# Differential attention over sixteen heads of eight: from stacked bf16 splits to fp32 row tiles of four heads

### What does this kernel compute?

```python
def _L1_cond_ref(x, w, weight, bias, affine_w, affine_b):
    styles = w @ (affine_w * gain).T + affine_b
    ...
    y = y * dcoefs[:, None, :]
    return jnp.clip(y + bias, -CLAMP, CLAMP)

def _L1_attn_ref(x, Wq, bq, Wk, bk, Wv, bv, Wp, bp, ...):
    q = (x @ Wq.T + bq).reshape(Bb, Nn, H, hd).transpose(0, 2, 1, 3)
    k = (x @ Wk.T + bk).reshape(Bb, Nn, H, hd).transpose(0, 2, 1, 3)
    v = (x @ Wv.T + bv).reshape(Bb, Nn, H, hd).transpose(0, 2, 1, 3)
    ...
    a1 = jax.nn.softmax(jnp.einsum('bhnd,bhmd->bhnm', q1, k1) * scale, axis=-1)
    x1 = jnp.einsum('bhnm,bhmd->bhnd', a1, v1).transpose(0, 2, 1, 3).reshape(Bb, Nn, C // 2)
    a2 = jax.nn.softmax(jnp.einsum('bhnd,bhmd->bhnm', q2, k2) * scale, axis=-1)
    x2 = jnp.einsum('bhnm,bhmd->bhnd', a2, v2).transpose(0, 2, 1, 3).reshape(Bb, Nn, C // 2)
    return jnp.concatenate([x1 - lv * x2, x2], axis=-1) @ Wp.T + bp
```

### What does the change do?

Queries and keys stay in fp32. Padded copies of the weights (`pads`) put the 8 channels of each of four heads at rows 0, 32, 64 and 96 of one projection, one projection for each group of four heads. Both passes of scores multiply 8 or 9 rows of a head, four heads in the four row groups of TensorE, each into its own PSUM bank. The maxima are written by VectorE into the ninth place of a cleared, wide tile, turned by TensorE, copied by ScalarE and added to the query tile by GpSimd; the ninth row of the keys is 1 by its bias. The bf16 splits, the stacks, their clears and all hops through DRAM are gone; the biases are loaded by eight small DMAs. PSUM is used in three rotating slots of two banks for both passes and the turns. Sixteen units are run with the group outermost in the first pass.

```diff
-        q_st = at(5 * TOK, 8 * TOK).bitcast(BF16)
-        k_st = at(13 * TOK, 8 * TOK).bitcast(BF16)
+        GROUPS = H // 4
+        k_aug = [at((5 + g) * TOK, TOK) for g in range(GROUPS)]
+        q_aug = [at((9 + g) * TOK, TOK) for g in range(GROUPS)]
+        wide = [at((13 + i) * TOK, TOK) for i in range(2)]
+        max_rows = [at((15 + i) * TOK, TOK) for i in range(2)]
+        pads = [at(20 * TOK + i * GROUPS * P, GROUPS * P) for i in range(2)]
...
+        def pool_bias_rows(pool):
+
+            pool.memset(bias_rows[0], 0.0).then_inc(sem("bias_rows_set"), 1)
+            pool.memset(bias_rows[1], 1.0).then_inc(sem("bias_rows_set"), 1)
+
+        def sync_biases(sp):
+
+            sp.wait_ge(sem("bias_rows_set"), 2)
+            for i, name in enumerate(("aqb", "akb")):
+                c = COLS[4, name][0]
+                src = packs[4][:, c:c + 1].rearrange("(d g r) o -> r d g o", d=HD, r=4)
+                for r in range(4):
+                    sp.dma_start(bias_rows[i][32 * r:32 * r + HD, :].unsqueeze(2), src[r],
+                                 allow_slow_non_contiguous=True).then_inc(sem("load_biases"), 16)
...
-        def pool_clear_stacks(pool):
+        def pool_pads(pool):
+
+            pool.wait_ge(sem("z_product"), 2)
+            for i in range(2):
+                pool.memset(pads[i], 0.0).then_inc(sem("pads_cleared"), 1)
+            pool.wait_ge(sem("load4"), 16)
+            for i, name in enumerate(("aq", "ak")):
+                pool.wait_ge(sem("pads_cleared"), i + 1)
+                pool.tensor_copy(pads[i].rearrange("p (g r c) -> p g r c", g=GROUPS, r=4)[:, :, :, 0:HD],
+                                 w(name).rearrange("p (d g r) -> p g r d", d=HD, r=4)).then_inc(sem("pads_ready"), 1)
+
+        def pool_diff(pool):
             pool.wait_ge(*prepared("x1_ready"))
             pool.memset(v9, 1.0).then_inc(sem("cleared"), 1)
             pool.wait_ge(sem("ln_centred"), 6)
-            pool.memset(q_st, 0.0).then_inc(sem("cleared"), 1)
-            pool.memset(k_st, 0.0).then_inc(sem("cleared"), 1)
-            pool.wait_ge(sem("cleared"), 5)
-            pool.memset(k_st[MAX_ROW:MAX_ROW + 32], 1.0).then_inc(sem("cleared"), 1)
-
...
+            for i in range(2):
+                pool.memset(wide[i], 0.0).then_inc(sem("wide_cleared"), 1)
+            for g in range(GROUPS):
+                pool.wait_ge(sem("max_copied"), g + 1)
+                pool.tensor_tensor(q_aug[g], q_aug[g], max_rows[g % 2], ALU.add).then_inc(sem("max_added"), 1)
+
+        UNITS = [(b, g) for b in range(B) for g in range(GROUPS)]
+        MAX_UNITS = [(g, b) for g in range(GROUPS) for b in range(B)]
...
+        TURN_AT = {4 * b + 5: b for b in range(B - 1)}
+        SLOTS = [("max", n) for n in range(2 * len(MAX_UNITS))] + [("exp", 0), ("exp", 1)]
+        for n in range(len(UNITS)):
+            if n + 1 < len(UNITS):
+                SLOTS += [("exp", 2 * n + 2), ("exp", 2 * n + 3)]
+            if n in TURN_AT:
+                SLOTS.append(("turn", TURN_AT[n]))
+        SLOTS.append(("turn", B - 1))
+
+        def slot(kind, n):
+
+            return banks(2 * (SLOTS.index((kind, n)) % 3))
+
+        def slot_free(pe, kind, n):
+
+            k = SLOTS.index((kind, n)) - 3
+            if k >= 0:
+                before, i = SLOTS[k]
+                pe.wait_ge(sem({"max": "neg_max", "exp": "probs_ready", "turn": "o_tok_ready"}[before]), i + 1)
...
+            def project(g, n):
+
+                for i in range(2):
+                    step = 4 * g + 2 * n + i
+                    if step >= 2:
+                        pe.wait_ge(sem("qk_ready"), step - 1)
+                    mm(banks(6 + i, 1), pads[i][:, tile[g]], yT[:, halves[n]], start=True,
+                       stop=True).then_inc(sem("qk_product"), 1)
+
+            def max_scores(u):
+                g, b = MAX_UNITS[u]
+                pe.wait_ge(sem("qk_ready"), 4 * g + 2 * (b // 2) + 2)
+                slot_free(pe, "max", 2 * u)
+                slot_free(pe, "max", 2 * u + 1)
+                for qt in range(2):
+                    for r in range(4):
+                        rows = slice(32 * r, 32 * r + HD)
+                        last = mm(slot("max", 2 * u + r // 2)[:, (r % 2) * BANK + qt * S:(r % 2) * BANK + (qt + 1) * S],
+                                  q_aug[g][rows, b * S + qt * P:b * S + (qt + 1) * P], k_aug[g][rows, bat[b]],
+                                  start=True, stop=True)
+                last.then_inc(sem("scores"), 1)
+
+            def turn_maxima(g):
+
+                pe.wait_ge(sem("neg_max"), 8 * g + 8)
+                pe.wait_ge(sem("qk_ready"), 4 * min(g + 3, GROUPS))
+                if g >= 1:
+                    pe.wait_ge(sem("max_copied"), g)
+                for t in range(NT):
+                    last = nc.tensor.transpose(banks(6)[:, tile[t]], wide[g % 2][:, tile[t]], idt)
+                last.then_inc(sem("max_turned"), 1)
+
+            def scores(n):
+                b, g = UNITS[n]
+                if b == 0:
+                    pe.wait_ge(sem("max_added"), g + 1)
+                slot_free(pe, "exp", 2 * n)
+                slot_free(pe, "exp", 2 * n + 1)
+                for kt in range(2):
+                    for r in range(4):
+                        rows = slice(32 * r, 32 * r + HD + 1)
+                        last = mm(slot("exp", 2 * n + r // 2)[:, (r % 2) * BANK + kt * S:(r % 2) * BANK + (kt + 1) * S],
+                                  k_aug[g][rows, b * S + kt * P:b * S + (kt + 1) * P], q_aug[g][rows, bat[b]],
+                                  start=True, stop=True)
                 last.then_inc(sem("scores_T"), 1)
...
+            for n in range(2):
+                pe.wait_ge(*prepared(f"y_ready{n}"))
+                project(0, n)
+            for t in range(NT):
+                last = mm(banks(4)[:, tile[t]], yT[:, tile[t]], w("av"), start=True, stop=True)
+            last.then_inc(sem("av_product"), 1)
+            for u, (g, b) in enumerate(MAX_UNITS):
+                if u == 1:
+                    pe.wait_ge(*prepared("av_ready"))
+                max_scores(u)
+                if b < 2 and g + 1 < GROUPS:
+                    if b == 0 and g >= 2:
+                        pe.wait_ge(sem("max_copied"), g - 1)
+                    project(g + 1, b)
+                if b == 2 and g:
+                    turn_maxima(g - 1)
+            scores(0)
+            turn_maxima(GROUPS - 1)
+            for n in range(len(UNITS)):
+                if n + 1 < len(UNITS):
+                    scores(n + 1)
+                if n == 0:
+                    pe.wait_ge(sem("sums_cleared"), 2)
                 values(n)
-                if n < 14:
-                    scores(2 * n + 4)
-                    scores(2 * n + 5)
-                if n % 4 == 0 and n:
-                    turn(n // 4 - 1)
-            turn(3)
+                if n in TURN_AT:
+                    turn(TURN_AT[n])
+            turn(B - 1)
...
+            def copy_maxima(g):
+
+                act.wait_ge(sem("max_turned"), g + 1)
+                if g >= 2:
+                    act.wait_ge(sem("max_added"), g - 1)
+                act.activation(max_rows[g % 2], banks(6), ACT.Copy).then_inc(sem("max_copied"), 1)
+
+            act.wait_ge(sem("load_biases"), 16 * 8)
+            for g in range(GROUPS):
+                for n in range(2):
+                    for i, dst in enumerate((q_aug, k_aug)):
+                        act.wait_ge(sem("qk_product"), 4 * g + 2 * n + i + 1)
+                        act.activation(dst[g][:, halves[n]], banks(6 + i, 1), ACT.Identity,
+                                       bias=bias_rows[i][:, g:g + 1]).then_inc(sem("qk_ready"), 1)
+                if g >= 2:
+                    copy_maxima(g - 2)
+            copy_maxima(GROUPS - 2)
             load_table(act, ACT.Exp)
-            for u in range(len(PAIRS)):
-                act.wait_ge(sem("scores_T"), u + 1)
+            for u in range(2 * len(UNITS)):
+                act.wait_ge(sem("scores_T"), u // 2 + 1)
                 if u >= 4:
                     act.wait_ge(sem("probs_used"), u // 2 - 1)
-                act.activation(probs[u % 4], banks(2 * (u % 2)), ACT.Exp, scale=HD ** -0.5).then_inc(sem("probs_ready"), 1)
+                act.activation(probs[u % 4], slot("exp", u), ACT.Exp, scale=HD ** -0.5).then_inc(sem("probs_ready"), 1)
+                if u == 1:
+                    copy_maxima(GROUPS - 1)
...
-        def sync_stack(sp):
-
-            for half in range(2):
-                for i in range(2):
-                    sp.wait_ge(sem("qk_split"), 2 * half + i + 1)
-                    sp.dma_start(qk_dram[i].rearrange("n p t -> p n t")[:, :, halves[half]],
-                                 qk_parts[i].rearrange("p (n t) -> p n t", n=3)[:, :, halves[half]]).then_inc(sem(f"qk_stored{half}"), 16)
-                if half == 0:
...
+            for u, (g, b) in enumerate(MAX_UNITS):
```

(119 more changed lines are left out.)

13 lines of the change are left out of this document (1 added, 12 removed).

### What did one profiled run look like?

How to read it: one execution, slowest core, us unless ns; L and a number is a source line. 1 busy time by engine, 2 the same in 40 slices (tenths; PEclk the granted TensorE clock), 3 DMA queues, 4 the chain that set the end, 5 groups by cost and what they waited for, 6 DMA issues and landing times.

```text
span 701.3 us, 7547 instructions
## 1 busy us (share of the span) xinstructions
PE 490.7 (70%) x2801; PEld 284.5 (41%) x2802; DVE 411.3 (59%) x640; ACT 279.1 (40%) x611; POOL 197.3 (28%) x96
## 2 busy tenths in 40 slices
PE   4984875871037225699402789989996899899967
PEld 4572322320013113355201754358852343488522
DVE  4327993436976327942599956656642566556423
ACT  0313993424020400178211017537725176387341
POOL 4520600009930000000297405414410064143200
PEclk9995999896568757799955799999998999999989
DMA  8007000000000575000000000000000000000000
GB/s 347 32 2 273 26 1 0 0 1 0 0 0 0 102 112 56 6 7 1 1 0 0 1 0 1 1 1 1 3 0 0 1 0 1 0 2 1 1 0 30
DMA packets 9338, 17.75 MB, mean 25 GB/s; under 512 B 2790, under 2 KB 7718, under 8 KB 8918
## 3 DMA queue, kind: packets, MB, share of 16 engines
q1 hardware_dynamic: 9302, 17.28, 9.4%
HBM read 14.92 MB, written 2.36 MB: 25 GB/s over the span
## 4 chain that ended last, share of the span: by engine, by line
PE 50%; DVE 25%; ACT 13%; DMA 6%; issue 4%; SPq 1%; POOL 0%; DVEq 0%; ACTq 0%
PE ps L1508 6%; ACT arena L372 5%; PE ps L1574 4%; PE ps L1538 3%; PE ps L1453 3%; PE ps L1462 3%; DMA qk_scratch<-arena 3%; PE ps L1522 3%; DVE sm L1204 3%; DMA arena<-qk_scratch 2%; DVE arena L1320 2%; PE ps L1444 2%; PE ps L651 2%; PE ps L1481 2%; PE ps L1558 2%
## 5 line engine op out<-in xcount | busy, mean ns | idle before, releaser
L1661 POOL TENSOR_TENSOR arena<-arena 128x1024 f32<-128x1024 f32 x16 | 37.7, 2359 | 88.0 <-DVE arena L1700 88.0
L1508 PE MATMUL ps<-arena 128*128 128x128 f32 (+1 forms) x256 | 53.5, 328 | 5.2 <-DVE arena L1712 3.9
L1099 ACT ACTIVATE arena<-ps 128x1024 f32<-128x1024 f32 x32 | 31.0, 1021 | 65.0 <-PE ps L1013 64.9
L1307 POOL TENSOR_TENSOR arena<-arena 128x1024 f32<-128x1024 f32 x5 | 15.1, 3031 | 147.4 <-ACT arena L1281 146.9
L1270 PE MATMUL ps<-pack_sb,arena 128*128 128x128 f32 x160 | 23.7, 321 | 40.3 <-DVE arena L1320 30.9
L1204 DVE TENSOR_REDUCE sm<-ps 128x8 f32<-128x2048 f32 (+1 forms) x19 | 35.8, 1945 | 24.8 <-PE ps L1053 24.8
L1053 PE MATMUL ps<-arena 128*128 128x256 bf16 x128 | 24.2, 354 | 37.3 <-DMA arena<-qk_scratch 28.8
L1732 DVE TENSOR_REDUCE sm<-ps 128x4 f32<-128x512 f32 (+1 forms) x32 | 26.4, 825 | 37.9 <-PE ps L1510 36.1
L1508 PEld LDWEIGHTS ps<-arena 128*128 128x128 f32 x256 | 38.5, 190 | 15.4 <-DVE arena L1712 6.1
L372 ACT ACTIVATE arena<-ps,sm 128x256 f32<-128x256 f32 x112 | 41.0, 919 | 9.4 <-PE ps L305 9.4
L1270 PEld LDWEIGHTS ps<-pack_sb,arena 128*128 128x128 f32 x160 | 23.1, 235 | 40.9 <-DVE arena L1320 31.2
(11 more groups left out here) (325 smaller groups left out, 1170.4 us busy)
## 6 DMA issues: line engine op xcount, KB each, us to landing
pack_sb<-pack SPq DMA_DIRECT2D x2, 2118.5 KB, 10.4
pack_sb<-pack SPq DMA_DIRECT2D x1, 1876.0 KB, 10.8
qk_scratch<-arena SPq DMA_DIRECT2D x4, 384.0 KB, 8.0
arena<-qk_scratch SPq DMA_DIRECT2D x4, 384.0 KB
arena<-qk_scratch SPq DMA_DIRECT2D x4, 256.0 KB
pack_sb<-pack SPq DMA_DIRECT2D x1, 1001.5 KB, 6.7
arena<-pack SPq DMA_DIRECT2D x1, 979.0 KB, 4.8
pack_sb<-pack SPq DMA_DIRECT2D x1, 836.5 KB, 12.1
```

The lines of the kernel that those rows point to most:

```text
L1099: act.activation(probs[u % 4], banks(2 * (u % 2)), ACT.Exp, scale=HD ** -0.5).then_inc(sem("probs_ready"), 1)
L1508: mm(ps[:, o:o + n], q_l[h][:, tile[t]], k_l[h // 2][:, k0:k0 + n], start=True, stop=False, skip_group_check=True)
L1661: pool.tensor_tensor(k_l[j % 4], k_l[j % 4], l_rot[j % 2], ALU.add).then_inc(sem("l_roped"), 1)
```

### How fast was the old version?

| | |
|---|---|
| time, median of 3 (lowest, highest) | 702.4 us (698.09, 703.28) |
| profiled execution, span | 701.3 us |
| busy PE, DVE, ACT, POOL | 490.7, 411.3, 279.1, 197.3 us |
| DMA moved | 17.75 MB |
| chain that ended last, by engine | PE 50%, DVE 25%, ACT 13%, DMA 6% |
| GpSimd clears of the stacks (L958, L959, L961) | start at 157.63, 171.32, 185.68 us |
| the input `yT` complete, next product starts | 227.25 us |
| chain waits for DMA through DRAM | 241.04 to 257.5 and 261.21 to 277.7 us |
| maxima end on the chain | 301.7 us |
| last exponential of this attention ends | 333.6 us |
| next stage starts (L910) | 341.8 us |
| exponentials of this attention (L1099) | 32, 31.0 us busy, 1,021 ns each |

### What happened to the run time?

New time over old: 0.966, so faster.

The changed kernel takes 679.4 us (678.8 to 679.7, four executions) against 701.8 us, the median of four: ratio 0.966, 95% interval 0.961 to 0.971, faster. The profiled execution has a span of 677.6 us, 23.7 us less than before.

| stretch | before, us | after, us | difference |
|---|---|---|---|
| from the pass L721 (now L720) to `yT` complete | 164.2 to 227.3 = 63.0 | 164.6 to 197.0 = 32.5 | -30.6 |
| `yT` to the end of the maxima | 74.5 | 58.8 | -15.7 |
| end of the maxima to the last product with the values | 33.1 | 53.8 | +20.7 |
| from there to the next stage | 7.0 | 8.7 | +1.7 |
| attention, sum of the last three | 114.6 | 121.4 | +6.8 |

A forecast was written before the change was run, and what follows sets the result against it. It took VectorE passes held by GpSimd's clears, then the attention's chain of maxima and exponentials, to bound the kernel: 702.4 - 30 (clears) - 15 (attention) + 5 (weight loads) = 662 us, range 645 to 692.

The forecast's parts named there:

- the first mechanism: Ahead of the attention: GpSimd's stack clears lengthen three VectorE passes by sharing a way to memory; about 30 us should go.
- The second stretch: The attention, 227.3 to 341.8 us: maxima 23 us less, exponentials 8 more, so 15 us saved before 5 given back.
- the first stretch: GpSimd's stack clears, 157.6 to 199.9 us, ahead of the attention: three VectorE passes shrink, together about 30 us.
- the 5 us given back: Attention: weight loads of 128 fp32 columns may be hidden badly in row tiles, adding 5 us.
- The hops through DRAM and the splits: Attention start: DRAM hops hold the first maxima back; after the change, projection and first scores take about 7 us.
- The step that 32 maxima give 38.6 us: Maxima pass: 32 maxima of 1.21 us, plus some 5 us lost around projections and turns: 51 us, 23 less.
- The 40 us expected for the exponentials: Exponentials: scores wait for the first of two exponentials and three turns share the rotation: 40 us, 8 more.
- The rival, row tiles one after the other: Both attention passes: a unit costs 4 us of TensorE instead of 1, about 732 us; chance of slower 0.08.

### Why was the prediction right, and which terms were off?

The forecast was 662 us in a range of 645 to 692, faster; 679.4 us was measured. The direction and the first mechanism were right. The second stretch, the attention, was mis-sized by 17 us and went the other way: 6.8 us longer where 10 us less were forecast. The faster kernel is due to the first stretch alone.

**The main cause: VectorE no longer waits for GpSimd's clears.** The forecast said that three VectorE passes ahead of the attention were long because GpSimd cleared the stacks at that time, and that about 30 us would go. The stretch from the first of these passes to the attention's input shrank by 30.6 us. With the old attention kept and the stacks cleared by transfers the kernel took 670.2 us against 703.4 us; with clears of nearly the old size put back into the changed kernel it took 707.3 us, against 679.4 us without them. The passes took 0.7 to 0.8 us without the clears and 7.7 to 14.2 us with them, each ending 0.5 to 0.6 us after a clear ended; with the last two clears 1.7 us shorter the passes behind them were 1.7 us shorter too. The waiting does not go by the size of the pass, since one over 128x4 was held for 10.19 us, and it does not strike every VectorE instruction, since a reduction over 128x1024 took its usual 1.22 us inside a clear. This agrees with the Trainium skill, "SBUF — State Buffer", section "SBUF: two separate sides": a port pair that VectorE and GpSimd share is an exclusive lock, which a VectorE instruction in a 2-port performance mode or a GpSimd instruction holds to its end while the other fully waits. Whether the passes held here ran in such a mode no trace shows. The page adds that transfers and engines cannot hold each other up. The run with transfers agrees: three passes of 0.81, 0.75 and 0.69 us beside 8.4 MB of fills.

**The new attention costs time instead of saving it.** The forecast was 15 us less, of which 5 us were given back. It takes 121.4 us against 114.6 us. Against the forecast it lost 7 us up to the end of the maxima, 13 from there to the last product with the values and 2 behind that; less the 5 us given back, that is the 17 us. Piece by piece:

- The hops through DRAM and the splits are gone as forecast: the first scores are done 6.8 us after the input, where 7 were forecast.
- The step that 32 maxima give 38.6 us and some 5 us more are lost between scores is too small. VectorE was busy 37.7 us, but its waits for TensorE came to 15.2 us, and the maxima end 58.8 us after the input, not 51.
- The 40 us expected for the exponentials are the large miss: 53.8 us from the end of the maxima to the last product with the values. Forty us over 16 units are 2.5 us for each, and that holds where the clock is full: a plain unit takes 2.37 us, where ScalarE alone would need 2.04 us. But six whole units ran at half the clock, at 3.85 us each, and the scores of a seventh: 6 x 1.48 + 0.9 = 9.8 us, and more in the turns between them.
- The 5 us given back for weight loads of 128 columns named the wrong thing. Eight fp32 products of 256 columns take 1.07 to 1.18 us at the full clock, so the loads are hidden.
- The rival, row tiles one after the other with some 732 us, is refuted by the same number.

**The term that was missing is TensorE's clock.** The forecast priced its units of TensorE by rows at the full 2.4 GHz and had no term for 1.2 GHz. In the changed kernel's trace the granted clock is 0.71 over the maxima pass, 0.50 for 28 us of the exponentials and 1.00 for the rest of them. In the maxima pass a plain unit takes 2.57 us at the full clock and 3.62 us at half (241.41 to 245.03 us on the chain). Before, much of the half clock fell where TensorE had slack: into the wait for transfers (0.50 from 241 to 256 us, TensorE idle) or behind VectorE's maxima (0.51 from 284 to 292 us, VectorE busy 7.3 of 8 us); the exponentials ran at 1.00. After, the attention's chain is mostly TensorE, and a half clock goes straight into the time. An estimate from both unit prices: the exponentials (9.8 us), four plain units of the maxima pass (4 x 1.05 us), two of its units with their projections (5 us), three turns (2 us) and the last product (1.7 us) make about 23 us, so at the full clock the attention would have taken about 98 us, where the forecast had 100 us before the 5 us given back. No run had the full clock throughout, so this sum is worked out and not shown. What is shown is the other side: in an execution with extra products in the maxima pass, whose clock was 0.50 over the whole exponentials pass, the same instructions took 69.7 us in place of 53.8 us. Four executions of that one kernel took 674.5 to 696.2 us at mean granted clocks of 0.883 down to 0.852.

**What stays open** is why the clock fell. The stretch at 0.50 from 256 to 284 us has TensorE busy all the time. Filling the idle gaps of the maxima pass with the same kind of row tiles left the clock and the time (679.9 us) as they were. Filling them with full-array products kept the clock up to 236 us in one kernel and only to 212 us in another with the same maxima pass. The Trainium skill, "TensorE: Matmul & The Clock Gate", Part 1, describes a clock that recent activity releases; by that rule alone the unbroken work should have brought 1.00 back soon, and 28 us at 0.50 (72 us in the kernel with the maxima pass filled) do not agree with it.

### What carries over to other kernels?

Look for a VectorE pass that takes many times the length of its twin elsewhere, and for the GpSimd instruction that ends just before it does: a large clear that looks free because GpSimd is idle can stand on the chain through another engine. Moving such a clear to the transfer queues (670.2 us) brought more here than rewriting the stage that needed it (679.4 us). When a change takes waits for transfers away and leaves TensorE as the limit, price its units at both clock levels, since slack had hidden the lower one before.

### What did the runs show of the hardware that was not expected?

- TensorE stayed at 1.2 GHz through 28 us in which it was busy without a gap, and through 72 us at 98% busy in one execution of a kernel with filling in the maxima pass.
- A GpSimd clear on 32 partitions took as long as one on 128 for the same columns (12.48 against 12.59 us for 14,336 columns of bf16), and held the VectorE pass that waited for it to its end (12.50 us). A pass over four columns was held as one over 1,024 was, and a reduction was not held at all.
- Four fp32 row tiles of 8 rows with 128-column weights do 8 products of 256 columns in 1.07 us at the full clock, about what the column tiles of the product with the values take (0.98 us).
